# Attention values: one wait ahead of a slot's four value products in place of a wait at each

**Profiler page.** One profiled execution on the slowest core, in us unless ns is written; L12 is line 12 of the kernel. 1 busy time (PEld: TensorE's weight loads), 2 busy tenths in 40 slices (PEclk: granted clock), 3 DMA queues, 4 the chain that ended last, 5 costly groups with the idle time before them and its releaser, 6 DMA issues.

```text
span 277.5 us, 5273 instructions
## 1 busy us (share of the span) xinstructions
PE 218.4 (79%) x1572; PEld 128.5 (46%) x1572; DVE 207.9 (75%) x610; ACT 144.8 (52%) x289; POOL 114.5 (41%) x154
## 2 busy tenths in 40 slices
PE   2467879875889678889587876999998699979580
PEld 1333634322244333354234333356886678857480
DVE  6958998899797497775998842645988294879664
ACT  2241133653366579847535314769655836679420
POOL 5680310029000703666217789100272004888770
PEclk9996589999799999999997979999999799999865
DMA  6100007494000000000001115500012932541312
GB/s 186 39 0 1 7 6 226 118 258 125 2 1 1 1 4 1 2 1 2 0 3 48 57 50 111 117 0 2 5 50 75 191 107 59 160 116 32 86 43 82
DMA packets 30523, 16.47 MB, mean 59 GB/s; under 512 B 12316, under 2 KB 29217, under 8 KB 30497
## 3 DMA queue, kind: packets, MB, share of 16 engines
q1 hardware_dynamic: 28657, 12.86, 18.1%
q0 software_dynamic: 1536, 3.15, 4.0%
q10 hardware_dynamic: 304, 0.13, 0.2%
HBM read 5.58 MB, written 7.86 MB: 48 GB/s over the span
## 4 chain that ended last, share of the span: by engine, by line
PE 28%; DVE 23%; POOL 20%; issue 13%; ACT 8%; DMA 5%; POOLq 1%; DVEq 0%; SPq 0%; ACTq 0%
POOL kd L636 10%; POOL xg L626 8%; PE banks L1279 6%; DVE mx L969 5%; PE banks L1109 3%; PE banks L1262 3%; PE banks L1248 3%; PE banks L1240 2%; PE banks L1272 2%; ACT pr L781 2%; DVE kdr L932 2%; DMA w<-xg 2%; DVE xn L954 2%; ACT w L792 1%; DVE krest L923 1%
## 5 line engine op out<-in xcount | busy, mean ns | idle before, releaser
L969 DVE TENSOR_REDUCE mx<-banks 128x2 f32<-128x308 f32 x128 | 54.5, 472 | 7.6 <-PE banks L1248 7.2
L781 ACT ACTIVATE pr<-banks 128x512 f32<-128x512 f32 x80 | 45.5, 588 | 13.0 <-PE banks L1262 12.6
L1248 PE MATMUL banks<-kd,qs 128*128 128x308 f16 x128 | 35.1, 307 | 13.6 <-DVE mx L969 11.4
L592 POOL TENSOR_TENSOR rstd<-varp,powc 128x4 f32<-128x4 f32 x8 | 8.5, 1059 | 89.3 <-DVE varp L829 89.3
L636 POOL DMA_INDIRECT kd<-yg,slot x24 | 30.9, 1287 | 22.7 <-DMA yg<-pr 15.7
L1183 PE MATMUL banks<-w2h,hh 128*128 128x128 f16 (+1 forms) x176 | 35.1, 230 | 5.2 <-DVE hl L840 5.2
L1184 PE MATMUL banks<-w2l,hh 128*128 128x128 f16 (+1 forms) x176 | 35.1, 230 | 0.0
L1185 PE MATMUL banks<-w2h,hl 128*128 128x128 f16 (+1 forms) x176 | 35.1, 230 | 0.0
L626 POOL DMA_INDIRECT xg<-setup,slot x24 | 23.7, 987 | 15.1 <-DVE slot L1050 8.2
L1248 PEld LDWEIGHTS banks<-kd,qs 128*128 128x128 f16 x128 | 12.5, 99 | 35.9 <-issue 27.0
L840 DVE TENSOR_TENSOR hl<-w,hh 128x1024 f16<-128x1024 f32 x22 | 26.9, 1221 | 2.6 <-ACT hh L726 2.3
(11 more groups left out here) (224 smaller groups left out, 482.8 us busy)
## 6 DMA issues: line engine op xcount, KB each, us to landing
yg<-pr SPq DMA_DIRECT2D x10, 256.0 KB, 2.6
xg<-zeros SPq DMA_DIRECT2D x1, 1536.0 KB, 7.0
xs<-in_x SPq DMA_DIRECT2D x4, 256.0 KB, 3.7
w<-in_L_ffn_rw SPq DMA_DIRECT2D x1, 1024.0 KB, 5.4
xg<-zeros SPq DMA_DIRECT2D x1, 1024.0 KB, 10.8
out_x<-xb SPq DMA_DIRECT2D x4, 256.0 KB, 2.2
xg<-setup,slot POOLq DMA_INDIRECT x24, 2.2
kd<-yg,slot POOLq DMA_INDIRECT x24, 3.1
```

Of the source, the lines that this page charges most:

```text
L781: act.activation(pr[:, k % PR, :], banks[:, SCOREB + k % 2, :], ACT.Exp, scale=SCALE).then_inc(exp_done, 1)
L969: nc.vector.tensor_reduce(mx[:, s, 2 * c:2 * c + 2, t], banks[:, n % MAXBANKS, 0:2 * KEYS].rearrange("p (g k) -> p g k", k=KEYS), axis=AX. ...
L1248: mm(banks[:, n % MAXBANKS, 0:2 * KEYS], qs[:, b % 2, s, t * 128:(t + 1) * 128], kd[:, b, s, 2 * c:2 * c + 2, 0:KEYS], start=True, stop=Tr ...
```

**Old kernel.**

- median of 3 runs: 278.7 us (278.59 to 280.71)
- the profiled execution: 279.22 us, span 277.5 us
- TensorE matmul busy: 218.4 us (79%)
- VectorE busy: 207.9 us (75%)
- ScalarE busy: 144.8 us (52%)
- GpSimd busy: 114.5 us (41%)
- `L781`, exponentials: 80, 588 ns each
- `L1279`, four value products of a slot: 128 instructions, 649 ns each, 0.3 us idle before them

**Reference program.**

```python
x = x + cross_attention(layernorm(x), ctx)     # x: 4 x 512 x 128, ctx: 4 x 154 x 128
x = x + moe(layernorm(x))                      # 8 routed experts, top 2, and a shared one

# cross_attention: 16 heads of 8
sc = einsum('bhqd,bhkd->bhqk', Q, K) / sqrt(8)
sc = where(mask, sc, -inf)                     # mask over queries, from |x|
o  = einsum('bhqk,bhkd->bhqd', softmax(sc), V)
return o @ Wo + bo
```

**Patch.** The four products of a slot follow one wait for the slot's last exponential. Before, product g waited for the exponential of its own head.

```diff
                 elif name == "sums":
 
+                    pe.wait_ge(exp_done, (b * SL + i + 1) * (G + 1))
                     for g in range(G):
                         k = (b * SL + i) * (G + 1) + 1 + g
-                        pe.wait_ge(exp_done, k + 1)
                         mm(banks[g * R:(g + 1) * R, PVB, :], va[:, b, i * G + g, :], pr[:, k % PR, :],
                            start=False, stop=True, skip_group_check=True).then_inc(sums_done, 1)
```

**Effect.** Slower: a run takes 1.1% more time than it did.

The kernel with one wait took 282.99 us (median of 4 runs, 282.11 to 283.78), beside 279.44 us of the kernel before in the same set (4 runs, 278.59 to 280.71). The ratio is 1.0114, with a 95% interval of 1.0062 to 1.0166. The predicted range ended at 280.3 us. Every ratio is of fast runs alone, without those over 1.5% above the fastest of their kernel, and it is not the quotient of the two medians (1.0127 here).

What follows compares the result with a forecast made beforehand. Between 45 and 185 us no single engine was taken to set the pace. At most 0.6 us off for waits and 1.2 us on for held-back products nearly cancel, giving 278.9 us, range 277.6 to 280.3 us.

Steps and rivals of the forecast that it cites:

- three products held back behind the last exponential: Value products of a waiting slot: all four run side by side after the wait, 1.06 us instead of 1.04 us.
- the waits saved: Value products on TensorE: three of four waits per slot go, 48 in all, gaining at most 0.6 us in sixteen slots.
- the six waits of the view: Ahead of the value products, an exponential ended idle time six times, 3.5 us in all, taken as six waiting slots.
- The bound of 0.2 us a slot: Value products of six waiting slots: even at 0.2 us each the loss is 1.2 us, only partly on the path.
- the terms of the waits: Value products over all slots: at most 0.6 us off for removed waits, 1.2 us on for held-back products, nearly cancelling.
- The rival it named: TensorE idles through late exponentials at lowered clock: 0.88 us in each of six slots, 284.0 us; slower by over 1%: 0.07.

Runs made afterwards that it cites:

- the third trace of the kernel before: The unchanged kernel timed against itself in five rounds, which also gave a trace: 279.52 us (12 runs), ratio 0.9978; the profiled execution took 280.84 us.
- added products: The changed kernel plus 6 and 12 unread TensorE products where TensorE stood still, against the kernel before: 280.5 us (10 runs), ratio 1.0009.

**Why the prediction was wrong.**

**The main cause.** Most of the 3.5 us by which the changed kernel's first four runs lay above the kernel before is not the change. It is where the stretches lie in which TensorE ran at 1.2 GHz instead of 2.4: that is shown for the one of the four that was profiled; the three others left no trace. In the profiled one TensorE ran at 1.2 GHz from 133 to 137, 140 to 144 and 171 to 182 us, on the path. The section with the first two, up to the cast that starts the row of 16 gathers on GpSimd, took 20.16 us; it takes 17.80 us at full clock in the kernel before, and it took 20.01 us in another execution of the changed kernel with the same two stretches. The section behind the gathers took 19.17 us, and 16.64 us in the executions of the changed kernel that had full clock there: 2.5 us for the third stretch. The profiled execution of the kernel before had lost only 1.0 us to such a stretch on the path (76.88 instead of 75.87 us for eight slots). Other profiled executions of the changed kernel had other stretches and took 279.8, 279.38 and 279.22 us. Timed again in 12 runs each, it stood at 1.0022 (0.9991 to 1.0053) and 1.0036 (1.0000 to 1.0072) of the kernel before, and the kernel before itself, timed in the same way, at 0.9978 (0.9945 to 1.0011).

**What the change costs by itself.** The prediction said that three products held back behind the last exponential run side by side with the fourth and cost 0.02 us a waiting slot (0.2 us as a bound), in six slots, and that this nearly cancels against the waits saved. The mechanism was right: in two traces with nearly the same pattern of the clock, the four products took 1.06 us behind the wait and the last one alone 1.04 us. The size was off: the copy out of the bank started 0.12 to 0.14 us later per waiting slot. The trace of the kernel before had shown it, not in the products' own times but in when the copy that reads them starts: 1.21 us after the start of four products released together (at 144.39 us), and 1.08 us after that of the last one alone (at 174.14 us).

```profile
145.60 0.60 ACT L787 ACTIVATE oT<-banks 128x512 f32<-128x512 f32 x1 [1.17 <-PE banks L1279]
...
175.22 0.60 ACT L787 ACTIVATE oT<-banks 128x512 f32<-128x512 f32 x1 [1.14 <-PE banks L1279]
```

The number of waiting slots was off too: the six waits of the view are five of weight loads and one of a matmul, in four slots; with the change seven slots wait. At full clock the way from the first copy out to the ninth took 76.03 to 76.13 us in four traces with the change and 75.87 us in the one without it, and the way from the last normalising step on GpSimd to the last copy out 16.64 instead of 16.36 and 16.37 us. So 0.16 to 0.26 us and 0.27 us can be seen on the path. The bound of 0.2 us a slot held, and the saved waits brought nothing that a trace shows.

**The step that failed: the range.** It was 277.6 to 280.3 us, from the terms of the waits and the three runs known then (278.59 to 280.71 us), as if executions of one program differed by a microsecond or two. The sum had no term for where the low stretches lie: it put that at nothing, without a reason. The kernel before alone ran from 277.16 to 282.09 us, over 65 runs in the later sets, and the changed one from 278.28 to 283.78 us. The medians of the two repeats, 280.33 and 280.95 us, lie just above the range too, since the kernel before stood at 280.08 and 279.44 us in those sets and not at the 278.7 us of the three runs. The page before had the sign of it: a granted clock at seven tenths or less in slices spread over the whole span.

**The rival it named.** The strongest slower case was the clock falling while TensorE waits for a late exponential, 0.88 us in each of six waiting slots, 284.0 us (with the four slots that did wait it would have been 282.2 us). The first time, 282.99 us, is close to that, but not for that reason. The clock was low in two of the sixteen slots' products, and the score products, the transposes and the product of the rest were slowed as well (0.63 instead of 0.38 us for a score product, 1.92 instead of 1.02 us for the product of the rest). The chance of 0.07 was given with that reason alone; it should have been for any low stretch that happens to stand outside the gathers. Nor is the clock lower on average with the change: over the runs of the two repeats it was 0.941 and 0.935, beside 0.938 and 0.940 for the kernel before, and in the profiled execution of 283.78 us it was 0.949.

**What came ahead of the long stretch.** In that first trace TensorE stood still for 3.11 us before 172 us, the clock fell within that time, and it was back at 182 us; with 0.59 us of idle time at that place, in the first trace before, the clock stayed full. The normalised rows for which TensorE waited came 1.99 us late there, but that is not needed: in the third trace of the kernel before they were on time (the step that makes them started at 168.90 us, beside 168.83 us in the first), TensorE had finished its earlier work sooner and waited 3.13 us, and the clock was low from 169 to 173 us.

```profile
170.09 1.08 PE L1109 MATMUL banks<-ident,xn 128*128 128x128 f32 x4 [3.13 <-POOL xn L599]
```

Shorter waits went both ways: in all seven traces without added products TensorE waits 1.74 us near 132 us, and in five of them the clock fell within 2 us behind that wait. The Trainium skill (TensorE: Matmul & The Clock Gate, section "What's actually happening") says that idleness brings the clock to half, sustained work brings it back, and that what watches the activity doesn't start anew with a kernel, so that the same kernel differs from run to run. The traces here agree: two levels (windows at 0.50 and 1.00 of full clock), a fall within the two waits of over 3 us, and four patterns in four traces of one program.

**What stays open.** That all four runs of the first set stood at 282.11 us or more: of the 25 later executions of the same kernel three did (282.69, 282.6 and 282.56 us; all 25 lay between 278.28 and 282.69 us). If executions were independent draws, four in a row would be very unlikely. Runs of one set may share something, such as the chip, which differed between the repeats; no run here tells. Nor is a loss of up to 0.7% by the change ruled out, only 0.8% and more. Both repeats lie above 1, and weighted by the width of their intervals they stand together at 1.0028 (1.0005 to 1.0051 if they are independent), 0.8 us, so a small loss is more likely than none; the sections at full clock show 0.4 to 0.5 us of it. A rival that stays untested is that the change moves the odds: all four traces of the changed kernel without added products have a stretch that begins between 132 and 135 us, and two of them the costly pair, while one of the three traces of the kernel before has such a stretch and none the pair. Seven traces are too few to tell that from chance.

**What to carry to other kernels.**

Where TensorE's clock goes up and down within a kernel, look in more than one trace at where it is low and whether those stretches lie on the path, before a difference of 1% is explained by the change; time the old kernel against itself with the same number of runs. To price a small change, compare traces whose low stretches lie in the same places. Several products that use different columns of the array and are released together cost hardly more than the last one alone (here the copy that reads them started 1.21 us after the start of four, and 1.08 us after that of one), so waiting for the last input loses little, and waiting for each input gains little. Read such a price from the start of the step that waits for the products.

**What was not expected of the hardware.**

- A stretch at 1.2 GHz cost anything from nothing to 2.5 us here, by its place and its length. Under the gathers, at 162 to 166 us in the first trace before, the last normalising step on GpSimd (`L599`), which the chain reaches behind the gathers, started on time, 24.81 us after the cast (168.83 - 144.02), as at 170.82 - 146.01 = 24.81 us in a trace with full clock there. Behind the gathers, on the path, stretches of 4, 5 and 11 us (169 to 173, 173 to 178 and 171 to 182 us) lost 0.7, 1.1 and 2.5 us.
- The idle time of TensorE's matmuls that an exponential ended, ahead of the value products, was 0.3 us in each trace of the kernel before and 3.4 to 3.6 us in those of the changed one, and at full clock the path grew by 0.2 us over eight slots and by 0.27 us behind the gathers. The view of a line adds the waits of the weight loads to them: 3.5 us, and 9.9 to 10.2 us.
